# Context key jobs inside the self attention: their stores two units later in the DMA queue, their two products one step apart

**Trace summary.** The page is one execution under the profiler, slowest core; times in us unless marked ns, Lnnn a source line. Parts: engine busy times, 40 slices in busy tenths (PEclk is TensorE's granted clock), DMA queues, the critical chain, the costliest instruction groups (busy, mean ns, idle before and its releaser), DMA issues. The chain is left out here.

```text
span 4657.3 us, 87581 instructions
## 1 busy us (share of the span) xinstructions
PE 3724.9 (80%) x33692; PEld 1724.4 (37%) x33692; DVE 3016.8 (65%) x6165; ACT 2510.2 (54%) x3319; POOL 824.3 (18%) x832
## 2 busy tenths in 40 slices
PE   5999999957777886688866887768866888668879
PEld 2555555534533223332333223332233323232236
DVE  4666666653356984489655994579844895559931
ACT  3555555534244783457633774447823676337733
POOL 2434343320131002400032001310023000320000
PEclk9999999978877997889977998889977999779979
DMA  2000000012122212322122221222123121222201
GB/s 55 5 10 5 10 5 1 1 51 85 37 77 55 49 38 64 74 46 45 33 78 65 45 52 40 73 57 46 36 67 79 37 52 26 83 61 49 48 20 32
DMA packets 208528, 208.57 MB, mean 45 GB/s; under 512 B 29438, under 2 KB 179034, under 8 KB 206938
## 3 DMA queue, kind: packets, MB, share of 16 engines
q1 hardware_dynamic: 208090, 202.69, 18.3%
HBM read 137.55 MB, written 64.18 MB: 43 GB/s over the span
## 5 line engine op out<-in xcount | busy, mean ns | idle before, releaser
L1330 ACT ACTIVATE probs<-psum 128x1024 f32<-128x1024 f32 x1472 | 1496.7, 1025 | 633.7 <-PE psum L1189 616.1
L1351 DVE TENSOR_REDUCE mp<-psum 128x1 f32<-128x400 f32 (+1 forms) x3072 | 1601.7, 569 | 159.1 <-PE psum L1159 150.2
L1202 PE MATMUL psum<-probs,v_ctx 128*9 128x256 f32 (+1 forms) x9984 | 776.8, 384 | 0.0
L1159 PE MATMUL psum<-kst,qst 57*128 57x400 bf16 (+1 forms) x3072 | 534.5, 344 | 283.2 <-DVE mp L1351 212.3
L1189 PE MATMUL psum<-qst,kst 57*128 57x256 bf16 (+1 forms) x5888 | 596.4, 282 | 18.5 <-DMA qst<-srow 17.5
L839 DVE TENSOR_REDUCE mp<-psum 128x2 f32<-128x928 f32 (+1 forms) x256 | 287.3, 1122 | 305.1 <-PE psum L658 304.4
L328 POOL TENSOR_SCALAR rstd<-mv 128x2 f32<-128x2 f32 x84 | 19.1, 228 | 2323.9 <-DVE mv L353 2323.9
L1189 PEld LDWEIGHTS psum<-qst,kst 57*128 57x128 bf16 (+1 forms) x5888 | 180.4, 97 | 646.2 <-issue 549.2
L1364 DVE TENSOR_REDUCE nm<-psum 128x2 bf16<-128x512 f32 x448 | 288.8, 692 | 183.6 <-PE psum L1166 175.3
L787 ACT ACTIVATE probs<-psum 128x1024 f32<-128x1024 f32 (+1 forms) x256 | 248.1, 970 | 162.4 <-PE psum L684 156.3
L953 POOL TENSOR_TENSOR psumm<-psumm,probs 128x512 f32<-128x512 f32 x192 | 259.7, 1353 | 405.8 <-ACT probs L787 391.8
(11 more groups left out here) (203 smaller groups left out, 4807.3 us busy)
## 6 DMA issues: line engine op xcount, KB each, us to landing
kst<-k_ctx_parts SPq DMA_DIRECT2D x192, 200.1 KB
kst<-k_ctx_parts SPq DMA_DIRECT2D x192, 100.1 KB
qst<-q_parts SPq DMA_DIRECT2D x224, 56.0 KB
kst<-k_self_parts SPq DMA_DIRECT2D x192, 56.0 KB
qst<-q_ctx_parts SPq DMA_DIRECT2D x192, 56.0 KB
kst<-k_ctx_parts SPq DMA_DIRECT2D x192, 50.0 KB
l_moe_w<-in_L_w SPq DMA_DIRECT2D x32, 256.0 KB, 2.8
W<-in_layers SPq DMA_DIRECT2D x7, 1155.0 KB
```

Of the source, the lines that this page charges most:

```text
L1159: mm = pe.matmul(psum[:, bank(n + hh), 0:cut[c + 1] - cut[c]], qst[rows, r, j, qt * P:(qt + 1) * P], kst[rows, r, j, cut[c]:cut[c + 1]], s ...
L1202: mm = pe.matmul(psum[VW * c:VW * c + VC, AB, 0:S], v[0:n, b, t, 4 * quad + c, :], probs[0:n, m % NP, (2 * hh + j) * S:(2 * hh + j + 1) * ...
L1330: act.activation(probs[0:n, s % NP, :], psum[0:n, slot(("step", s)):slot(("step", s)) + 2, :].rearrange("p a n -> p (a n)"), ACT.Exp, scal ...
L1351: dve.tensor_reduce(mp[:, u % 2, 2 * j + qt, hh, c:c + 1], psum[:, bank(n + hh), 0:cut[c + 1] - cut[c]], op=ALU.max, axis=AX.X).then_inc(m ...
```

**Timings so far.**

| what | before |
|---|---|
| median of three runs | 4657.65 us |
| profiled execution, its time | 4659.06 us |
| its span | 4657.3 us |
| TensorE busy | 3724.9 us (80%) |
| VectorE busy | 3016.8 us (65%) |
| ScalarE busy | 2510.2 us (54%) |
| GpSimd busy | 824.3 us (18%) |
| first layer's self attention steps, 1302 to 1412 us: TensorE busy, granted clock | 82.03 us of 110, 0.86 |

**Reference program.**

```python
for i in range(NL):                       # NL = 6, B = 4, D = 128, H = 16, HD = 8
    xn = _adaln(x, noise_emb, n1_w[i], n1_b[i])
    q, k, v = jnp.split(xn @ qkv_w[i].T, 3, axis=-1)      # 256 tokens
    ...                                                   # rope on q and k
    x = x + _attn(q, k, v, src_mask).reshape(B, L, D) @ so_w[i].T
    xn = _adaln(x, noise_emb, n2_w[i], n2_b[i])
    q = _rope((xn @ cq_w[i].T).reshape(B, L, H, HD))
    k = _rope((context @ ck_w[i].T).reshape(B, LC, H, HD))  # 1601 context tokens
    v = (context @ cv_w[i].T).reshape(B, LC, H, HD)
    a = _attn(q, k, v, ctx_mask).reshape(B, L, D) @ co_w[i].T
    ...
```

**Change tried.** The store of later job i stands in the queue behind the loads of unit i + 4, where it was unit i + 2. A job's straight product and its cosine multiplication stand at the end of the unit's first step; the swapped product and its sine multiplication stay at the end of the second. The order in which the PSUM banks are used follows.

```diff
-            if s in later_at:
-                uses["job", later_at[s]], count = count, count + 2
+            if s + 1 in later_at:
+                uses["straight", later_at[s + 1]], count = count, count + 1
+            if s in later_at:
+                uses["swapped", later_at[s]], count = count, count + 1
...
-                    if 0 <= u - 2 < len(later):
-                        store(NJ + u - 2)
-                for i in range(max(0, UNITS - 2), len(later)):
+                    if 0 <= u - 4 < len(later):
+                        store(NJ + u - 4)
+                for i in range(max(0, UNITS - 4), len(later)):
                     store(NJ + i)
...
-                def later_job(j):
-
-                    job, n = jobs[j], uses["job", j]
+                def straight(j):
+                    job, n = jobs[j], uses["straight", j]
                     wait(pe, max_read, n - MBANKS + 1)
                     pe.matmul(psum[:, bank(n), 0:job["n"]], job["w"], job["rhs"], start=True, stop=True).then_inc(straight_made, 1)
-                    wait(pe, max_read, n - MBANKS + 2)
-                    pe.matmul(psum[:, bank(n + 1), 0:job["n"]], job["ws"], job["rhs"], start=True, stop=True).then_inc(swapped_made, 1)
+
+                def swapped(j):
+                    job, n = jobs[j], uses["swapped", j]
+                    wait(pe, max_read, n - MBANKS + 1)
+                    pe.matmul(psum[:, bank(n), 0:job["n"]], job["ws"], job["rhs"], start=True, stop=True).then_inc(swapped_made, 1)
...
                     for u, t in pv_steps[s]:
                         product(u, t)
+                    if s + 1 in later_at:
+                        straight(later_at[s + 1])
                     if s in later_at:
-                        later_job(later_at[s])
+                        swapped(later_at[s])
```

VectorE's program is split in the same way, and GpSimd's total waits for the swapped product's use:

```diff
-                    pool.wait_ge(max_read, uses["job", j] + 2)
+                    pool.wait_ge(max_read, uses["swapped", j] + 1)
```

More of the change, by code:

```diff
@@ L1385, in remainder, with straight @@
                     dve.tensor_tensor(rest[:, j % JB, 0:n], tot[:, j % JB, 0:n], hi[:, j % JB, 0:n], ALU.subtract).then_inc(rest_done, 1)
-                def later_job(j):
-                    job, n, use = jobs[j], jobs[j]["n"], uses["job", j]
+                def straight(j):
+                    job, n = jobs[j], jobs[j]["n"]
                     of = lambda a: a.rearrange("p (b s) -> p b s", s=job["cos"].shape[2])
@@ L1391, in later_job, with swapped @@
                     wait(dve, total_made, j - JB + 1)
-                    dve.tensor_tensor(of(mixA[:, j % JB, 0:n]), of(psum[:, bank(use), 0:n]), job["cos"], ALU.mult).then_inc(max_read, 1)
+                    dve.tensor_tensor(of(mixA[:, j % JB, 0:n]), of(psum[:, bank(uses["straight", j]), 0:n]), job["cos"], ALU.mult).then_inc(max_read, 1)
+                def swapped(j):
+                    job, n = jobs[j], jobs[j]["n"]
+                    of = lambda a: a.rearrange("p (b s) -> p b s", s=job["cos"].shape[2])
                     dve.wait_ge(swapped_made, j + 1)
-                    dve.tensor_tensor(of(mixB[:, j % JB, 0:n]), of(psum[:, bank(use + 1), 0:n]), job["sin"], ALU.mult).then_inc(max_read, 1)
+                    dve.tensor_tensor(of(mixB[:, j % JB, 0:n]), of(psum[:, bank(uses["swapped", j]), 0:n]), job["sin"], ALU.mult).then_inc(max_read, 1)
                 dve.memset(psum[:, AB, 0:S], 0.0).then_inc(acc_cleared, 1)
```

**Outcome.** New time over old: 0.9614, so faster.

The changed kernel took 4477.36 us (median of four runs, 4473.54 to 4478.54) against 4656.84 us for the kernel before in the same rounds: a ratio of 0.9614, 95% interval 0.9597 to 0.9631, or 179.5 us less. The forecast was 4550 us with a range of 4515 to 4605 us: the direction was right, the gain was much larger than forecast.

The account below looks back on a forecast made before the run. It took SyncE's in-order queue in the self attention as the bound: 12 units from about 7.2 to 5.6 us, 19 us a layer, times six 115 us, cut to 108 us for returning waits; 4550 us, range 4515 to 4605 us.

Parts of the forecast that it names:

- the queue, in order and held by the low part, sets the pace: Self attention: SyncE's in-order queue holds row and later loads behind a store whose last part GpSimd only just made.
- the waits for zeros and shift row go: Self attention of six layers: per layer 11.3 us of waits on the loads and 8.0 us on the rows.
- a unit without waits takes 5.6 us: Self attention: a unit waiting for no transfer takes 5.6 us, read from 1352.00 to 1357.63, against 6.8 us each.
- the split is worth 0.1 to 0.3 us a unit: Self attention: one product behind each step relieves the heavy step by 0.9 us; estimated gain 0.1 to 0.3 us a unit.
- the sum: 12 units of each layer fall from about 7.2 to 5.6 us: 19 us a layer, times six 115 us.
- the last units hardly change: Self attention: only 12 of the units gain; the last ones were taken to stay about as they were.
- the clock adds to the loss: Self attention: after a wait for transfers the straight product takes 1.38 us, not 0.94.
- something should be taken off, since the queue will be nearly full and waits come back: SyncE's queue: nine issues take 4.7 us a unit, below 5.6; some waits return, so 115 us becomes 108 us.
- The rival in which ScalarE waits for a store to free a part's buffer: Self attention: buffers occupied two units longer delay ScalarE's high part, 1.2 us in 13 units, 4750 us; chance of slower 0.04.

**Why the direction was right and the size was wrong.**

Some words first. A unit is one of the sixteen pieces of a layer's self attention, with one context key job in it. The parts are the three bf16 pieces of a job that are stored, high, middle and low. The row is a unit's shift row, and the zeros are the last transfer of a later unit's loads.

The main cause of the outcome is that in the units that load, SyncE's queue no longer stands for a part that isn't made yet, with the next unit's row and loads behind it. With the stores moved two units back and nothing else the kernel took 4503.83 us, 155.0 us less than before, of the 179.5 us in all. With the split of the products and nothing else it took 4653.19 us, 5.7 us less. With the split and the stores only one unit later it took 4480.01 us, all of the gain, because the parts are just ready by then.

**That the queue, in order and held by the low part, sets the pace, and that the waits for zeros and shift row go: right, but for the part that holds it most.** Before, matmuls of the first layer's steps waited 11.3 us for the zeros and 2.2 us for the row, and now not at all. Over the whole kernel the matmuls' waits for the zeros fell from 148.4 to 84.0 us and those for the row from 17.5 us to nothing; what is left lies outside these steps. The forecast named the low part, and it is indeed stored as soon as it is made. But the queue stood mostly for the middle part: from 1302 to 1384 us 19.4 us in 8 waits, against 3.7 us in 9 for the low part. ScalarE makes the middle part only behind an exponential of a later unit, and so the delay came round again. A late row meant late zeros, TensorE waited for them and then worked for a while at the lower clock, its scores came late, the exponential after them, and the next middle part. In the stand of 4.26 us from 1351.90 the scores that the exponential waited for had themselves waited for no transfer; TensorE came late to them, after a wait of 2.56 us for the zeros.

**That a unit without waits takes 5.6 us: wrong, and this is the term that was mis-sized.** It was read from one unit of the kernel before, 1352.00 to 1357.63 us, which begins with a straight product of 1.38 us instead of 0.94: 0.44 us of it is a slower clock, and such a unit was itself an aftermath of a wait. With only the stores moved the unit takes 5.20 us, and in the changed kernel 5.02.

**That the split is worth 0.1 to 0.3 us a unit: right once the stores are moved, but left out of the sum.** A unit goes from 5.20 to 5.02 us with it. With the stores where they were it gave 5.7 us in the whole kernel. Together the first twelve units of the first layer fell from 7.22 to 5.05 us each, 26.0 us, where the sum had 19.

**That the last units hardly change: wrong.** They load nothing new, but their rows stood behind stores as well. The last three fell from 5.33 to 3.93 us each, 4.2 us a layer or 25 us in all, a term that the sum had at nothing. With only the stores moved they take 4.38 us.

**That the clock adds to the loss: right in kind, not in the sum.** Over a third of the gain shows up as shorter busy time. TensorE was busy 82.03 us before and 71.03 us after in the first layer's steps, and 66.6 us less over the whole kernel for the same matmuls, while the mean granted clock of these steps rose from 0.86 to 0.96. At the lower of its two levels (1.2 GHz) the two matmuls of a straight product take 1.70 us together, at 2.4 GHz 0.94. After each of the five waits for the zeros, of 1.9 to 2.6 us, slow matmuls came back: behind the one that ended at 1347.47 the granted clock was 0.55 from 1349.20 to 1353.00. In the changed kernel it is 1.00 from 1310 to 1374 us. The Trainium skill, "TensorE: Matmul & The Clock Gate", section "Part 1: The HAM clock gate", has the half rate for an idle engine and the full rate for a busy one, and these rows agree. No run took the clock's share away by itself; it was measured only along with the waits.

**That something should be taken off, since the queue will be nearly full and waits come back: wrong.** Nine issues are about 5 us a unit and the unit is 5.0 us, yet no matmul waits for a transfer. One row leaves 0.28 us after it is made, and even a store whose issue takes 1.63 us, behind which the next row leaves 1.19 us after it is made, doesn't reach TensorE. The rival in which ScalarE waits for a store to free a part's buffer didn't appear either: in the whole of the changed kernel no high part waited for a store. The three buffers were enough.

The forecast took 115 us and then 108 us. With the measured units in the sum it would have been (26.0 + 4.2) x 6 = 181 us: 41 us more from the first twelve units, 25 from the last three, and nothing taken off.

**What to carry to other kernels.**

In a queue that issues in order, put a store behind the loads that matter at the place where its data are already there, and find that place by comparing when the producer ends with when the queue comes by; one place further than that bought nothing here. To price the removal of a wait, take the undisturbed period from stretches whose matmuls all run at full clock, and count the matmuls that the wait slows down afterwards, which were over a third of the gain here. A better balance on the engines showed almost no gain while the queue paced the loop (5.7 us, against 26.5 us behind the moved stores), so measure it after the queue is free.

**What the runs showed of the hardware that was not expected.**

An issue of a store on SyncE, 0.52 to 0.60 us as a rule, took 1.58 and 1.63 us at two places of the changed kernel's first layer, at no cost to TensorE. Why is not shown. And the cost of waits in TensorE's own busy time: 82.03 us before against 71.03 us after in the first layer's steps, with no matmul added or taken away.
